# Attention scores as three split products, and ten instead of thirteen context blocks ahead of the first pair

**Profile.** One profiled execution on the slowest core, in us unless ns is written; L12 is line 12 of the kernel. 1 busy time (PEld: TensorE's weight loads), 2 busy tenths in 40 slices (PEclk: granted clock), 3 DMA queues, 4 the chain that ended last, 5 costly groups with the idle time before them and its releaser, 6 DMA issues. The chain is left out here.

```text
span 1390.8 us, 27013 instructions
## 1 busy us (share of the span) xinstructions
PE 1339.4 (96%) x7848; PEld 1130.1 (81%) x7848; DVE 1004.8 (72%) x2957; ACT 877.7 (63%) x2532; POOL 770.7 (55%) x993
## 2 busy tenths in 40 slices
PE   6569999999999999999999999999999999999998
PEld 6457888888888888888888888888888888888876
DVE  4458777777777777777777777777778777777763
ACT  4556667666666666666666666667666666666652
POOL 2344556566555656555565655555565555655644
PEclk8869999999999999999999999999999999999999
DMA  5421111111121122111111211111111110111100
GB/s 178 139 64 37 61 50 30 60 60 60 41 60 48 33 60 60 57 44 57 46 38 60 61 56 45 55 38 48 61 60 54 41 45 26 33 45 46 30 16 23
DMA packets 106803, 73.92 MB, mean 53 GB/s; under 512 B 67744, under 2 KB 85088, under 8 KB 106656
## 3 DMA queue, kind: packets, MB, share of 16 engines
q1 hardware_dynamic: 106656, 72.20, 17.2%
HBM read 40.25 MB, written 31.92 MB: 52 GB/s over the span
## 5 line engine op out<-in xcount | busy, mean ns | idle before, releaser
L381 PE MATMUL bkM<-we,x2T 128*128 128x512 f32 x3072 | 791.4, 401 | 0.8 <-DVE ctx_sb L1240 0.7
L381 PEld LDWEIGHTS bkM<-we,x2T 128*128 128x128 f32 x3072 | 552.8, 189 | 120.7 <-ACT a_out L838 7.8
L838 ACT ACTIVATE a_out<-bkM,gate 128x256 f32<-128x256 f32 x512 | 216.1, 479 | 157.9 <-PE bkM L381 156.5
L1240 DVE SCALAR_TENSOR_TENSOR ctx_sb<-bkM,gate,ctx_sb 128x256 f32<-128x256 f32 x384 | 184.7, 481 | 101.7 <-PE bkM L381 90.1
L623 POOL TENSOR_TENSOR a_sum<-a_sum,a_out 128x256 f32<-128x256 f32 x256 | 188.3, 735 | 120.4 <-ACT a_out L838 88.8
L610 POOL TENSOR_TENSOR probs<-probs,p_inv 128x308 f32<-128x308 f32 x128 | 89.5, 700 | 223.7 <-DVE p_inv L1133 223.7
L572 POOL TENSOR_TENSOR rstd<-ve,minus_half 128x4 f32<-128x4 f32 x64 | 65.1, 1017 | 145.8 <-DVE ve L1032 143.5
L572 POOL TENSOR_TENSOR q_r<-q_ve,minus_half 128x8 f32<-128x8 f32 x64 | 105.7, 1652 | 51.1 <-DVE q_ve L1118 51.1
L723 ACT ACTIVATE xn<-x_sb,shift,rstd 128x256 f32<-128x256 f32 x128 | 66.5, 590 | 83.1 <-DVE shift L1041 83.1
L628 POOL TENSOR_TENSOR ctx_sb<-a_sum,ctx_sb 128x256 f32<-128x256 f32 x128 | 94.6, 739 | 17.0
L799 ACT ACTIVATE probs<-bkA,s_bias,q_r 128x77 f32<-128x77 f32 x128 | 51.3, 411 | 74.7 <-DVE s_bias L1128 74.7
(11 more groups left out here) (196 smaller groups left out, 2592.7 us busy)
## 6 DMA issues: line engine op xcount, KB each, us to landing
x_sb<-in_x SPq DMA_DIRECT2D x32, 512.0 KB, 3.8
out<-ctx_sb SPq DMA_DIRECT2D x64, 256.0 KB, 2.2
v_rows<-v_nat SPq DMA_DIRECT2D x38, 256.0 KB, 2.3
kd<-kT_rows SPq DMA_DIRECT2D x128, 38.5 KB, 2.5
vf<-v_rows SPq DMA_DIRECT2D x128, 38.5 KB
kT_rows<-kT_sb SPq DMA_DIRECT2D x38, 128.0 KB, 2.1
ctx_late<-in_ctx SPq DMA_DIRECT2D x25, 128.0 KB, 3.5
stage<-in_L_ffn_We SPq DMA_DIRECT2D x2, 1024.0 KB, 6.0
```

The lines of the kernel that those rows point to most:

```text
L381: mm = nc.tensor.matmul(out, l, r, start=(i == 0), stop=(i == len(terms) - 1))
L838: ins = nc.scalar.activation(a_out[:, t % 2, (e // 4) * 2 + i], bkM[1][:, i * D:(i + 1) * D], ACT.Copy, scale=gate[:, m.parity, t, e:e + 1])
L1240: nc.vector.scalar_tensor_tensor(out=acc_v[:, t], in0=bkM[0][:, i * D:(i + 1) * D], scalar=gate[:, m.parity, t, e:e + 1], in1=src, op0=ALU ...
```

**Starting point.**

| | before |
|---|---|
| median of three | 1390.33 us (1389.95 to 1392.05) |
| profiled execution | 1392.79 us, span 1390.8 us |
| PE busy | 1339.4 us (96%) |
| DVE, ACT, POOL busy | 1004.8, 877.7, 770.7 us |
| granted PE clock, 50 to 100 us | 0.70 of full speed |
| granted PE clock, 200 us to 1200 us | 1.00 |

**Computes.**

```python
# x: (64, 256, 256)   ctx: (64, 77, 256)   4 heads of 64
q = rms_norm(layernorm(x) @ Wq);  k, v = split(ctx @ Wkv);  k = rms_norm(k)
attn = softmax(einsum('bqhd,bkhd->bhqk', q, k) / 8)
x = x + tanh(g_xattn) * (einsum('bhqk,bkhd->bqhd', attn, v) @ Wfc + fc_b)
# top 2 of 8 experts per token with a capacity of 97 a batch and expert, weights by softmax
x = x + tanh(g_ffn) * sum_over_kept_experts(weight * layernorm(x) @ We[e])
```

**Change tried.**

- `FILL_BLOCKS` is 10 instead of 13. Blocks 10, 11 and 12 move from the fill into rounds; 29 pairs carry a block instead of 26.
- `qT`, `kT_sb`, `kd` and the stored keys have a high and a low half. ACT writes the high half of each, DVE subtracts it for the low half (`kT_part`, `q_part` on DVE, new). Keys are split once a block, before they are stored. The scores become three float32r products for each head pair, six a tile.
- The transfer of the keys to `kd` is eight DMAs a pair instead of four.
- The experts' first-half weights are split in the fill's blocks 5 to 8; layernorm and the load of pair 0's x come earlier in the fill; the key transpose of a round's block comes behind both query transposes in the second round.

```diff
-FILL_BLOCKS = 13
+FILL_BLOCKS = 10
...
-        kT_sb = sb("kT_sb", [P, 3, KC, P])
-        kd = sb("kd", [P, BP, KC, 2, LK])
+        kT_sb = sb("kT_sb", [P, 3, 2, KC, P], F32R)
+        kd = sb("kd", [P, 2, BP, KC, 2, LK], F32R)
...
-        qT = sb("qT", [P, KC, TOK])
+        qT = sb("qT", [P, 2, KC, TOK], F32R)
...
-        a_out = sb("a_out", [P, 2, E // 2, D])
+        a_out = stage[:].rearrange("p h (e d) -> p (h e) d", d=D)[:, 0:E].rearrange("p (i e) d -> p i e d", i=2)
...
-        HI_AT = {1: 1, 6: 2, 7: 3}
-        LN1_STATS, LN1_SHIFT, LN1_ROWS = 1, 2, 2
+        HI_AT = {1: 1, 3: 2, 4: 3}
+        EXPERT_HI_AT = {5 + ep: (0, ep) for ep in range(E // 2)}
...
             load_weights([0])
+            load(Pair(0, 0))
             load_ctx(0)
-            load(Pair(0, 0))
...
-                    for m in range(KC):
-                        sp.dma_start(kd[h, :, m, j], kT_of[f.n][h, :, m]).then_inc(kd_in.sem, 16)
+                    for a in range(2):
+                        for m in range(KC):
+                            sp.dma_start(kd[h, a, :, m, j].bitcast(F32), kT_of[f.n][h, a, :, m]).then_inc(kd_in.sem, 16)
...
+            def kT_part(c):
+                rows = block_rows(c)
+                dve.wait_ge(kT_hi, c + 1)
+                nc.vector.scalar_tensor_tensor(
+                    out=kT_sb[:, c % K_HELD, 1, :, 0:rows], in0=kT_psum(c)[:, :, 0:rows], scalar=qk_w[:, 2:3],
+                    in1=kT_sb[:, c % K_HELD, 0, :, 0:rows].bitcast(F32), op0=ALU.mult, op1=ALU.subtract
+                ).then_inc(kT_copied, 1)
+
+            def q_part(f, i):
+                dve.wait_ge(qT_hi.sem, qT_hi.at(f, i + 1))
+                half = slice(i * LQ, (i + 1) * LQ)
+                lo(qT[:, 1, :, half], qT_half(f, i), qT[:, 0, :, half]).then_inc(qT_done.sem, 1)
...
                 if k == 7 and f:
+                    q_part(f, 0)
                     q_sums(f, 1)
                     q_mean(f, 1)
                 if k == 8:
+                    if f:
+                        q_part(f, 1)
                     chunk(k, m, p)
+                    if f and block_of(f):
+                        kT_part(block_of(f))
...
                 for m in range(KC):
-                    mm = pe.matmul(s_bank[t][:, m * 2 * LK:(m + 1) * 2 * LK], qT[:, m, t * P:(t + 1) * P],
-                                   kd[:, t // SUB, m].rearrange("p j k -> p (j k)"), start=True, stop=True)
+                    mm = product(s_bank[t][:, m * 2 * LK:(m + 1) * 2 * LK], [
+                        ([qT[:, a, m, t * P:(t + 1) * P] for a in range(2)],
+                         [kd[:, a, t // SUB, m].rearrange("p j k -> p (j k)") for a in range(2)])])
```

More of the change, by code:

```diff
@@ L110, in build @@
         ctx_rows = ctx_in.rearrange("b k d -> (b k) d")
-        kT_d = nc.dram_tensor("kT_rows", (P, KC, CTX_ROWS), F32, kind="Internal").ap()
+        kT_d = nc.dram_tensor("kT_rows", (P, 2, KC, CTX_ROWS), F32, kind="Internal").ap()
         v_d = nc.dram_tensor("v_rows", (CTX_ROWS, 2, D), F32, kind="Internal").ap()
-        kT_of = kT_d.rearrange("p m (n b k) -> n p b m k", b=BP, k=LK)
+        kT_of = kT_d.rearrange("p a m (n b k) -> n p a b m k", b=BP, k=LK)
         v_of = v_d.rearrange("(n b k) a d -> n k a b d", b=BP, k=LK)
@@ L248, in build @@
         v_hi, v_lo = sem("v_hi"), sem("v_lo")
-        kT_ps, kT_copied = sem("kT_ps"), sem("kT_copied")
+        kT_ps, kT_hi, kT_copied = sem("kT_ps"), sem("kT_hi"), sem("kT_copied")
         v_stored = [sem(f"v_stored{i}") for i in range(V_HELD)]
@@ L253, in build @@
         v_put = sig("v_put", 2 * len(V_PIECES), 16)
-        kd_in = sig("kd_in", 2 * KC, 16)
+        kd_in = sig("kd_in", 2 * 2 * KC, 16)
         q_ps = sig("q_ps", SUB)
@@ L259, in build @@
         qT_ps = sig("qT_ps", SUB)
+        qT_hi = sig("qT_hi", SUB)
         qT_done = sig("qT_done", SUB)
@@ L477, in store_kT @@
                 sp.sem_inc(waits_alone, 1)
-                sp.dma_start(kT_d[:, :, c * P:c * P + rows], kT_sb[:, at, :, 0:rows]).then_inc(kT_stored[at], 16)
+                sp.dma_start(kT_d[:, :, :, c * P:c * P + rows].rearrange("p a m r -> p (a m) r"),
+                             kT_sb[:, at, :, :, 0:rows].bitcast(F32).rearrange("p a m r -> p (a m) r")).then_inc(kT_stored[at], 16)
             def stored_until(last):
@@ L656, in first_round @@
             def first_round(f, g):
-                k_rsqrt(0)
-                k_rsqrt(1)
                 ln1(f)
-                k_rsqrt(2)
-                k_rsqrt(3)
+                for c in range(0, 4):
+                    k_rsqrt(c)
                 q_rsqrt(f, 0)
@@ L665, in first_round @@
                 q_rsqrt(f, 1)
-                for c in range(5, SCORE_BLOCK):
+                for c in range(5, FILL_BLOCKS):
                     k_rsqrt(c)
@@ L669, in first_round @@
                 for t in range(T):
-                    if SCORE_BLOCK + t < FILL_BLOCKS:
-                        k_rsqrt(SCORE_BLOCK + t)
                     normalise(f, t)
@@ L676, in second_round @@
             def second_round(p, f):
-                ln2(p)
                 q_rsqrt(f, 0)
@@ L681, in second_round @@
                     k_rsqrt(block_of(f))
+                ln2(p)
                 q_rsqrt(f, 1)
@@ L758, in kT_part, with expert_hi @@
                     act.wait_ge(kT_stored[c % K_HELD], stored(c - K_HELD, K_HELD))
-                copy(kT_sb[:, c % K_HELD, :, 0:rows],
+                copy(kT_sb[:, c % K_HELD, 0, :, 0:rows],
                      kT_psum(c)[:, :, 0:rows],
-                     scale=qk_w[:, 2:3]).then_inc(kT_copied, 1)
+                     scale=qk_w[:, 2:3]).then_inc(kT_hi, 1)
+            def expert_hi(k, ep):
+                act.wait_ge(stage_in[FRONT_WEIGHTS + k], 16)
+                pair = slice(ep * 2 * D, (ep + 1) * 2 * D)
+                nc.scalar.activation(we[:, 0, k, pair], stage[:, 1 - k, pair], ACT.Copy, scale=tanh_g[:, 1:2]
+                                     ).then_inc(hi_ready, 1)
             def contexts(blocks):
@@ L768, in contexts @@
                         act.wait_ge(setup_v, SETUP_V)
-                    if i >= 2:
+                    if 2 <= i < FILL_BLOCKS + 2:
                         kT_part(i - 2)
@@ L774, in contexts @@
                         weights_hi([HI_AT[i]])
+                    if i in EXPERT_HI_AT:
+                        expert_hi(*EXPERT_HI_AT[i])
             def xT_part(f, k):
@@ L791, in q_part @@
                 act.wait_ge(s_ps.sem, s_ps.before(f))
-                copy(qT[:, :, i * LQ:(i + 1) * LQ], qT_half(f, i)).then_inc(qT_done.sem, 1)
+                copy(qT[:, 0, :, i * LQ:(i + 1) * LQ], qT_half(f, i)).then_inc(qT_hi.sem, 1)
             def exps(f, t):
@@ L921, in first_round @@
                 gates()
-                contexts(range(0, 3))
+                contexts(range(0, 1))
                 ln1(f)
+                contexts(range(1, 3))
                 xT_part(f, 0)
@@ L952, in second_round @@
                     kv(block_of(f))
-                weights_hi([FRONT_WEIGHTS, FRONT_WEIGHTS + 1])
+                weights_hi([FRONT_WEIGHTS + 1])
                 q(f, 1)
@@ L956, in second_round @@
                 ln2(p)
+                q_part(f, 1)
                 if block_of(f):
                     kT_part(block_of(f))
-                q_part(f, 1)
                 x2T_part(p, 0)
@@ L985, in _ @@
         def _(dve):
-            dve.memset(kd[:].rearrange("p b c d e -> p (b c d e)"), 0.0).then_inc(setup_v, 1)
+            dve.memset(kd[:].bitcast(F32).rearrange("p a b c d e -> p (a b c d e)"), 0.0).then_inc(setup_v, 1)
             dve.memset(vf[:].bitcast(F32).rearrange("p a b c -> p (a b c)"), 0.0).then_inc(setup_v, 1)
@@ L1011, in expert_lo @@
             def expert_lo(k, ep):
-                dve.wait_ge(hi_ready, FRONT_WEIGHTS + k + 1)
+                dve.wait_ge(hi_ready, FRONT_WEIGHTS + (E // 2 if k else ep) + 1)
                 pair = slice(ep * 2 * D, (ep + 1) * 2 * D)
@@ L1096, in contexts @@
                         k_scale(i - 1)
+                    if 2 <= i < FILL_BLOCKS + 2:
+                        kT_part(i - 2)
                     if i < FILL_BLOCKS:
@@ L1100, in contexts @@
                         weights_lo([HI_AT[i]])
+                    if i in EXPERT_HI_AT:
+                        expert_lo(*EXPERT_HI_AT[i])
             def xT_part(f, k):
@@ L1329, in first_round @@
             def first_round(f, g):
+                ln1(f)
                 weights_lo([0])
+                ln1_shift(f)
                 ctx_lo(0)
                 gated_constants()
[L1334 to L1337, removed]
+                contexts(range(0, 3))
                 xT_part(f, 0)
@@ L1345, in first_round @@
                 q_mean(f, 1)
-                contexts(range(5, SCORE_BLOCK))
+                q_part(f, 0)
+                contexts(range(5, 6))
+                q_part(f, 1)
+                contexts(range(6, SCORE_BLOCK))
                 ln1(g)
@@ L1377, in second_round @@
```

(11 more changed lines are left out.)

**Effect.** Change in run time: -0.77%.

The changed kernel takes 1380.45 us (median of four executions, 1379.12 to 1381.47) against 1390.45 us (four executions as well): a ratio of 0.9923 (95% interval 0.991 to 0.9936), 10 us less. The forecast was 1393 us and slower. The profiled execution took 1381.47 us, with a span of 1379.7 us.

A forecast was written before the change was run, and what follows sets the result against it. It took PE as busy without gaps in the rounds, and mostly waiting for DVE and ACT in the fill. 1390.3 - 22 (fill) + 5.7 (blocks back in rounds) + 19 (split scores) = 1393 us, between 1362 and 1407 us.

The forecast's parts named there:

- low end: Rounds, scores: products go by their columns, 0.43 us a tile, 11 us less instead of 19 more; 1363 us, range from 1362.
- Blocks out of the fill: Fill: without three context blocks before pair 0's attention, 22 us off in all; rounds: the blocks come back, 5.7 us more.
- Each split product at a pace that its columns do not set: Scores: six float32r products held by their weight loads, 0.105 to 0.12 us each, 0.63 to 0.72 us a tile.
- That this is time of the kernel in the rounds: Rounds: PE has no gaps, so the split's 0.11 to 0.20 us a tile adds 14 to 25 us, taken as 19.
- VectorE's added work in the fill: Fill: the new subtractions on DVE push the scores back by some 4 us.
- the earlier split of the weights: Second half of the fill: half of the experts' weights, split earlier, give 4 us back.

**Why the prediction was wrong.**

The forecast was slower, 1393 us; the kernel got faster, 1380.45 us (ratio 0.9923). The measured outcome in one line: three context blocks taken out of the fill shorten it by 20 to 22 us and come back as 5 us of rounds, the earlier loads and weight splits give some 8 us more, and the split scores take 14 us back, nearly all of it in the fill. In the rounds the split costs only 2.5 us, because it also removed a stall of TensorE that had cost about as much as the added products.

The fill is everything ahead of the steady rounds; its end is marked here by the attention of the second pair of batches, pair 1.

Summed from one profiled execution of each kernel, with only the block count changed, then the other moves, then the split, in us:

| | fill, to the attention of pair 1 | from there to pair 31 | whole span |
|---|---|---|---|
| kernel before | 118.5 | 1212.2 | 1390.8 |
| ten blocks ahead | -22.0 | +5.2 | 1373.9 |
| the other moves: x, layernorm, expert weights earlier | -7.8 | -0.6 | 1365.5 |
| split scores | +12.0 | +2.5 | 1379.7 |

By the medians of four executions the three steps are -15.2, -9.7 and +14.1 us. The first differs from the table because the profiled execution of the kernel before had lost 1.8 us by 25 us, in a stretch where the programs are the same.

The forecast was 12.6 us too high. It charged the split 19 us in the rounds, where it cost 2.5; it gave it 4 us in the fill, where it cost 12.0; and it gave the other moves 4 us of gain, where they brought 8. The 16.5 us too much in the rounds is the main error; that the total is closer than that is luck, since the 8 us too little in the fill stand against it. The time lies within the stated range for no better reason: its low end stood for products paced by their columns, and they are not.

**Blocks out of the fill: right.** The prediction took 22 us off the fill for blocks that stood between the first scores and their attention, and added 5.7 us for them in the rounds. With the block count alone changed the kernel took 1376.3 us instead of 1391.5, the fill was 22.0 us shorter (20 by the medians), the rounds 5.2 us longer. One reading was off without harm: 1.54 us for a block's six products is the time from first start to last end, and they cost 1.39 us by the distance to the next start.

**Each split product at a pace that its columns do not set: right.** The prediction expected each to be held by its weight load, 0.105 to 0.12 us for a product of 154 columns. It takes 0.105 to 0.112 us, and cut to 78 columns it still takes 0.11 us. In the fill, where the granted clock is 0.50 of full speed at the scores (the 1.2 GHz level), it takes 0.21 us with either width. The Trainium skill, "TensorE: Matmul & The Clock Gate", section "LDWEIGHTS (loading the stationary operand)", puts a load at its columns over 1.2, in ns; for 128 columns that gives an estimate of 107 ns. The pace at full clock agrees; the 0.21 us at the lower level do not, and the page ties its figure to no clock. That the load is what sets the pace was not tried alone.

**That this is time of the kernel in the rounds: the step that failed.** The prediction said that PE, TensorE's matmuls, is busy without gaps in the rounds, so that PE time added there is kernel time, and charged 19 us. The products do add 0.42 us a round, 12 to 13 us, below the 14 to 25 us that it allowed. But the main error is the premise: the kernel before held a wait of nearly the same size, hidden by the way matmul records overlap: VectorE's tiny instructions for the gates ran into GpSimd's additions (0.69 us in the median for a four-column instruction that takes 0.16 us alone), and TensorE waited about 0.27 us for what VectorE did next and lost another 0.1 us in its first products. With those operands in PSUM the kernel before took 1381.4 us instead of 1391.2 us. The changed kernel's rhythm is shifted by a few hundredths of a microsecond, VectorE comes 0.01 us ahead of GpSimd instead of 0.04 us behind, and the wait is gone: there the same move of operands gains nothing (1382.6 us). So a round paid about 0.42 us and got back about 0.35. With plain scores put back in the changed kernel the wait returned and the round stayed at 40.72 us; with plain scores and the wait removed it took 40.38 us. The split was cheap in the rounds because it removed a stall that has nothing to do with scores. The Trainium skill, "SBUF — State Buffer", section "Who interferes with whom", says that a VectorE instruction with two SBUF inputs, or one in a two-port mode, and a GpSimd instruction that reads SBUF exclude each other, whichever starts first. The trace agrees: the instruction takes 0.71 us when it starts 0.04 us after the addition, 0.16 us when it starts 0.01 us before it, and 0.155 us with its result in PSUM. Which mode it ran in, no view shows.

**VectorE's added work in the fill: priced too low.** The prediction gave it 4 us there and set off another 4 us gained by the earlier split of the weights. The split cost 12.0 us of fill. Three quarters and more of that is not TensorE's: with two narrow products a tile instead of six, but all low halves still made and moved, the fill was only 2.8 us shorter, and part of that was a difference between executions. The waits point to the low half of the keys (`kT_sb`), which VectorE makes in 0.48 us behind ACT's high half. The last blocks' products ahead of the scores wait 5.9 us for it, against 2.9 us for ACT's copy with plain scores, and the products behind the scores 6.3 against 5.2 us. It delays more than its own time, since VectorE's next instruction, a row maximum that ACT needs, stands behind it: for what comes of such row maxima ACT waits 5.8 us in the fill with the split and 2.2 us with plain scores. And more of the fill runs at the low clock (0.70 granted from 50 to 100 us, 0.84 with plain scores). No run separates the low half of the keys from that of the queries or from the doubled key transfers. The earlier weights and x, which the prediction counted as 4 us, were worth about 8.

**A second path of the same length.** With TensorE's score work cut by about 1.8 us a round, the round took 40.9 us (40.7 without the 0.17 us of the gates' stall, which was partly back) and TensorE waited for ACT. So in the changed kernel TensorE's products and the path through ACT are about equally long, and shortening TensorE's alone gains nothing. From the first score product to the positions it is 10.1 us with little TensorE work and 10.2 us with all of it, but 9.7 us in the kernel before. VectorE's low half of the keys (0.47 us) stands in front of the first row maximum in the changed kernel, and the first exponential starts 2.2 us after the first score product instead of 1.8 us. That this is the cause of the longer ACT path is read from the traces and was not tried alone.

What stays open: why the changed rhythm puts VectorE just ahead of GpSimd. No run shifts that moment by itself. With two narrow products a tile it fell 0.27 us behind the addition's start and the stall was partly back, so the changed kernel got rid of it by luck of timing. That the stall was there could be read from the trace before; that the change would remove it could not.

**What to carry to other kernels.**

An engine that shows as 99.8% busy can still hold a wait in every round: compare the same run of products at several places of the round, and one that takes 1.67 us where its twins take 1.39 us may hold a wait; here its removal gained 8.8 us. Before a cost is charged to the rounds or taken as hidden, cut it out and see whether the round moves: here taking 1.8 us of work a round from the busiest engine gained nothing. In a fill, where engines wait for one another in turn, a small instruction can cost more than its own time, by what stands behind it in its engine's list: here 12 of the split's 14 us were lost in the fill. And differences of a fill between two executions need a mark at a point where both programs are still the same; here that mark alone was up to 2 us apart.

**What the runs showed of the hardware that was not expected.**

- VectorE and GpSimd held each other up by the order of a few hundredths of a microsecond: a VectorE instruction of four columns took 0.71 us when it started 0.04 us after a GpSimd addition, and 0.16 us when it started 0.01 us before one. When it started 0.27 us into the addition it took 0.50 us. Whenever it started inside the addition it ended about 0.03 us after it. With its result and one operand of its followers in PSUM it took 0.155 us in the median, and 0.166 us at most, in all 32 rounds, though it still started about 0.06 us after the addition.
- A float32r product costs the same 0.11 us at 78 and at 154 columns; at 256 columns it is 0.12 us. Each of these products loads its own 128 columns of weights. At the lower clock level (0.50 granted) it costs 0.21 us at 78 and at 154 columns.
- In the fill the same program steps came up to 2 us apart in two executions (24.7 and 26.6 us).
